# Value sums copied out earlier, and unread full-array products behind every second half of a value block

**Trace summary.** How to read it: one execution, slowest core, us unless ns; L and a number is a source line. 1 busy time by engine, 2 the same in 40 slices (tenths; PEclk the granted TensorE clock), 3 DMA queues, 4 the chain that set the end, 5 groups by cost and what they waited for, 6 DMA issues and landing times. The chain is left out here.

```text
span 1576.0 us, 24659 instructions
## 1 busy us (share of the span) xinstructions
PE 1314.0 (83%) x8443; PEld 735.4 (47%) x8443; DVE 922.8 (59%) x2838; ACT 788.1 (50%) x1543; POOL 519.3 (33%) x476
## 2 busy tenths in 40 slices
PE   3688898899894977853888888998889877999997
PEld 1344444444443646731333333333333235888885
DVE  3557676666654593454767767676777533343543
ACT  1145554455453844422256656556565544555553
POOL 3333552355122563734002303113030003444543
PEclk9976767576555998985568858677687658999998
DMA  4212211220203103432302022020220000000000
GB/s 99 33 29 42 42 20 24 42 42 17 27 2 97 40 0 108 89 67 38 103 16 42 11 32 35 8 42 11 32 38 5 2 7 14 14 13 14 13 20 14
DMA packets 55932, 53.00 MB, mean 34 GB/s; under 512 B 8000, under 2 KB 38720, under 8 KB 55824
## 3 DMA queue, kind: packets, MB, share of 16 engines
q1 hardware_dynamic: 51808, 48.33, 15.7%
q0 software_dynamic: 3696, 2.76, 1.3%
q10 hardware_dynamic: 320, 0.52, 0.1%
HBM read 15.74 MB, written 8.06 MB: 15 GB/s over the span
## 5 line engine op out<-in xcount | busy, mean ns | idle before, releaser
L433 ACT ACTIVATE a_prob<-a_ps_s 128x512 f32<-128x512 f32 (+1 forms) x896 | 465.0, 565 | 418.9 <-PE a_ps_s L505 416.2
L589 DVE TENSOR_REDUCE a_mx<-a_ps_m 128x1 f32<-128x512 f32 x512 | 327.2, 683 | 151.1 <-PE a_ps_m L520 150.2
L542 PE MATMUL a_ps_o<-a_prob,a_vst 128*32 128x256 f32 (+2 forms) x3840 | 365.5, 480 | 45.9 <-ACT a_oT L441 35.3
L520 PE MATMUL a_ps_m<-a_kst,a_qst 24*128 24x512 f32 (+3 forms) x1024 | 348.1, 570 | 46.9 <-DMA a_qst<-a_lo_q 36.9
L505 PE MATMUL a_ps_s<-a_qst,a_kst 25*128 25x512 f32 (+3 forms) x1024 | 309.3, 567 | 31.4 <-DMA a_qst<-a_mrow 22.8
L586 DVE CUSTOM_DVE_ANT_0 a_junk<-a_ps_m,maskw 128x384 f32<-128x384 f32 (+3 forms) x512 | 225.8, 487 | 152.8 <-PE a_ps_m L520 151.8
L505 PEld LDWEIGHTS a_ps_s<-a_qst,a_kst 25*128 25x128 f32 x1024 | 141.6, 238 | 226.9 <-issue 108.8
L520 PEld LDWEIGHTS a_ps_m<-a_kst,a_qst 24*128 24x128 f32 x1024 | 159.4, 239 | 81.7 <-issue 42.1
L542 PEld LDWEIGHTS a_ps_o<-a_prob,a_vst 128*32 128x32 f32 x3840 | 99.4, 130 | 181.6 <-issue 90.8
L371 POOL TENSOR_SCALAR_AFFINE_SELECT a_prob<-a_prob 128x512 f32<-128x512 f32 x128 | 79.5, 634 | 270.4 <-ACT a_prob L433 270.4
L338 POOL TENSOR_TENSOR a_rot_k<-a_rot_k,sin_table 128x512 f32<-128x512 f32 x16 | 20.3, 1270 | 330.6 <-DVE a_rot_k L597 330.6
(11 more groups left out here) (290 smaller groups left out, 1898.6 us busy)
## 6 DMA issues: line engine op xcount, KB each, us to landing
a_kst<-a_hi_k SPq DMA_DIRECT2D x128, 64.0 KB
a_qst<-a_hi_q SPq DMA_DIRECT2D x128, 64.0 KB
f_w<-in_L_ffn_W_dram SPq DMA_DIRECT2D x21, 256.0 KB, 3.5
a_kst<-a_lo_k SPq DMA_DIRECT2D x64, 64.0 KB
a_qst<-a_lo_q SPq DMA_DIRECT2D x64, 64.0 KB
x_tiles<-in_L_attn_x_dram SPq DMA_DIRECT2D x8, 256.0 KB, 4.7
normed_rows_dram<-f_nrm SPq DMA_DIRECT2D x8, 256.0 KB, 2.3
f_hT_hi<-expert_sums_dram SPq DMA_DIRECT2D x4, 512.0 KB, 6.0
```

Of the source, the lines that this page charges most:

```text
L433: act.activation(prob[k][:, i, 0:w], ps_s[g % SB][:, 0:w], ACT.Exp, scale=float(D) ** -0.5)\
L520: last = pe.matmul(ps_m[g % MB][:, col:col + w], qst[r][lo_row:end, t, P * j:P * j + P], kst[r][lo_row:end, t, 0:w], start=True, stop=True)
L542: last = pe.matmul(ps_o[VW * i:VW * i + VW, end - w:end], vst[b % 2][:, j, HG * t + i, :], prob[k][:, i, col + at:col + at + w], start=(j ...
L589: ins = dve.reduce_max(out, bank[:, col:col + w], AX.X)
```

**Old kernel.**

| | whole | first attention, 300 to 400 us | second attention, 1000 to 1100 us | dense part, 1400 to 1576 us |
|---|---|---|---|---|
| span (the profiled run itself took 1577.69 us) | 1576.0 us | 100 | 100 | 176 |
| TensorE busy | 1314.0 us | 93.11 | 90.27 | 164.68 |
| VectorE busy | 922.8 us | 65.05 | 68.61 | 76.41 |
| ScalarE busy | 788.1 us | 51.66 | 58.43 | 91.95 |
| granted TensorE clock | 0.773 | 0.66 | 0.72 | 0.97 |

**Task.**

```python
# first attention: causal, with an output projection
scores = jnp.einsum('bhqd,bhkd->bhqk', Q, K) / math.sqrt(Dh)
scores = jnp.where(causal, scores, jnp.finfo(scores.dtype).min)
attn = jax.nn.softmax(scores, axis=-1)
y = jnp.einsum('bhqk,bhkd->bhqd', attn, V)
...
# second attention: all keys, no projection
attn = jnp.einsum('bhnd,bhmd->bhnm', q, k) * scale
attn = jax.nn.softmax(attn, axis=-1)
out = jnp.einsum('bhnm,bhmd->bhnd', attn, v)
```

**Modification.** The copy of the value sums in the second attention moves from behind exponential 7 to behind exponential 5. In both attentions a helper `warm` is called behind each second half block: it waits until the bank of the next unit's scores is free, as those scores do anyway, and makes four products of 128 rows, 32 columns and 256 moving columns there, on the stacked keys. The scores then overwrite them. `warm` also runs behind a second half that is empty (causal, keys 2 and 3).

```diff
-            self.out_at = 7
+            self.out_at = 5
...
+                def warm(n, u):
+
+                    g = n * U + u + 1
+                    r, t = min(n + 1, G - 1) // NG % 2, min(n + 1, G - 1) % NG
+                    after(pe, s_exp, g - SB + 1)
+                    for i in range(HG):
+                        pe.matmul(ps_s[g % SB][VW * i:VW * i + VW, 0:2 * P], kst[r][:, t, VW * i:VW * i + VW].bitcast(F32),
+                                  kst[r][:, t, 0:2 * P].bitcast(F32), start=True, stop=True)
...
                                 values(n - back, j, half)
+                                if half == 1 and (n, u) != (G - 1, U - 1):
+                                    warm(n, u)
```

**Estimate beforehand.** The prediction took TensorE, at a lowered clock, to bound both attentions. With 461 us instead of 500 in the second and 397 instead of 430 in the first, about -70 us from 1595 gave 1525 us, range 1440 to 1650.

**Outcome.** The kernel now needs 6.0% less time.

The kernel takes 1498.54 us (median of 4 runs, 1494.58 to 1501.69) against 1599.73 us for the kernel before on the same chip (4 runs, 1583.93 to 1609.54). The ratio is 0.9397, 95% interval 0.9317 to 0.9477: 6% faster. The profiled executions differ by less, 1576.0 us of span before and 1500.0 us after, since the profiled run of before, at 1577.69 us, was quicker than all four.

A forecast was written before the change was run, and what follows sets the result against it.

The forecast's parts named there:

- the likeliest case: Both attentions: clock full for about 80% of the time against some 40%, about -70 us from 1595.
- That the clock, not TensorE's occupancy, bounds the stages: Both attentions: TensorE bounds them at clocks of 0.66 and 0.72; a two-unit round takes 1.00 us at full, 1.74 at half.
- That array-filling work brings the clock back: Both attentions: 250 array-filling blocks, 142 to 252 us of TensorE time, keep the clock full about 80%, against some 40%.
- The credit for the gain: Second attention: the earlier copy removes nearly all of 33.7 us of waits; denser array work keeps the clock full.
- The pass at full clock in the second attention: Second attention: about 14.5 us a pass now, 13 with four blocks and without the wait, near VectorE's 11.
- The first attention: First attention: a pass falls from 13.4 us on average to 12.4, so 32 passes take 397 us instead of 430.
- The strongest way to the other side: Both attentions: the clock does not answer, blocks are paid mostly at half, about 1720 us; any slower result had 0.28.

**Why the prediction came out right in its time, and wrong in two of its terms.**

The time lies within the range given, and close to the likeliest case: 1525 us were forecast and 1498.54 measured, a gain of 101 us where 70 were forecast. That the sum came this near is in part luck. Of the forecast gain 39 us belonged to the second attention and 33 to the first; the profiles show 73 and 4, and the two misses offset each other.

The main cause of the measured outcome is the earlier copy of the value sums in the second attention, helped by the unread products there. With the copy alone the kernel took 1528.4 us against 1584.58, ratio 0.9597; with the products alone 1563.66; with both 0.9397 of the kernel before. In the profiles the second attention shrank from 492.7 us to 444.1 with the copy, to 480.6 with the products, to 419.7 with both; the first went from 402.4 to 398.4 with both.

- **That the clock, not TensorE's occupancy, bounds the stages: borne out for the second attention.** With the copy alone the same products there kept TensorE busy for 397.5 us instead of 436.6, at a mean clock of 0.83 instead of 0.72; with both parts the clock is 0.96, and VectorE's share rose from 69 to 82 of 100 us.

- **That array-filling work brings the clock back: borne out as a mechanism.** The products do not stop the falls of the clock; they end them sooner. In stretches of one microsecond of the second attention, the clock was at 0.55 or below in 18 spells before and in 19 with the products alone, but a spell took 14.4 us on average before and 4.9 with them. When the added products had 24 rows instead of 128, in one run that also had the earlier copy, the clock there was 0.72 with TensorE busy 497 of 517 us, and the kernel took 1677.73 us; with 128 rows it was 0.96 with TensorE busy 388 of 420. The Trainium skill, in "TensorE: Matmul & The Clock Gate", section "HAM oscillation — how this bites in real kernels", blames idle gaps between bursts of products for a clock that keeps falling. The traces agree where, in the kernel after, TensorE stands from 1128.8 to 1134.3 us for the row of maxima and the clock falls to half within that pause; but in the run with thin products the clock came up at 916 us and was at half again at 923, though TensorE had stood for only 0.1 us in between, so here the measurement goes beyond that rule.

- **The credit for the gain: mis-sized.** The prediction counted the removed wait as 33.7 us, about 1.5 us each time, and left the clock to the products. Moving the copy alone shortened the second attention by 48.7 us, although TensorE's pauses fell by only 9.5 us net, since 33 us of waits for the row of maxima (which a transfer brings for each pass) came in their place. The rest, 39.2 us, is the higher clock: the spells at 0.55 or below went from 18 to 9, and their sum from 260 us to 147. One fall is seen in the kernel before, by stretches of one microsecond (span, then busy time and count of TensorE, weight loads, VectorE, ScalarE, GpSimd; then clock, DMA share, GB/s):

```profile
901.00:902.00 1.00, 0.43 (x4) 0.12 (x1) 1.00 (x3) 0.87 (x3) 0.00 (x0) 1.00 0.16 65
902.00:903.00 1.00, 0.06 (x4) 0.09 (x8) 0.67 (x2) 0.84 (x2) 0.00 (x0) 1.00 0.19 68
903.00:904.00 1.00, 1.00 (x16) 0.34 (x20) 0.00 (x0) 0.00 (x0) 0.00 (x0) 1.00 0.50 113
904.00:905.00 1.00, 1.00 (x16) 0.59 (x12) 0.93 (x2) 0.96 (x2) 0.00 (x0) 0.94 0.53 68
905.00:906.00 1.00, 1.00 (x12) 0.27 (x9) 1.00 (x3) 1.00 (x3) 0.00 (x0) 0.50 0.59 74
```

  TensorE stands for most of 901 to 903 us; its value block starts at 902.94, right behind ScalarE's copy of 902.23 to 902.83, and at 905 its clock is halved although it is busy again. Not every fall comes from such a pause: the thin products' fall at 923 us had none. With the products alone the waits stayed (39.7 us), and so did the falls, though each was shorter.

- **The pass at full clock in the second attention: right in its number, not in its sum.** 13 us were estimated with the blocks and without the wait; neighbouring passes of the kernel after take 13.14 and 12.84 us. But the prediction's own terms, 14.5 us for the pass as it was, four blocks of 0.57 us and a wait of 1.5 us less, make 15.3, so that 13 came out is luck. Measured at full clock, a pass took 13.4 us before (888.8 to 902.2 us), 12.5 with the copy alone, and 13.1 with both: the four blocks cost 0.6 us a pass there and not 2.3. The stage was forecast at 461 us for 32 passes; 31 took 419.7, because the clock was 0.96 where full speed for 80% of the time, a mean of 0.90, was assumed.

- **The first attention: wrong.** A gain of 33 us was forecast, 4 came, and even these lie within the spread of the profiles (390 to 410 us in three without the products in that stage, 392 and 398 in two with them). The step that failed is that time follows the clock. The clock did rise, from 0.66 to 0.85 over the stage, and TensorE's busy time fell from 362.6 us to 333.2; but its idle time rose from 39.8 us to 65.2. The row of maxima waits in SyncE's queue behind 24 transfers that stack the next batch's keys and queries, 17 us of issues, and faster passes come to it too early: TensorE's wait for it grew from 21.2 us to 41.1 in this stage. The clock fell shortly before the longest wait shown, at 241 to 242 us, and came back only behind it, at 262. With the 8 transfers of low parts left out from batch 2 on, so that the scores used old ones, the wait fell to 6.7 us, the first attention took 336.5 us instead of 398.4, and the kernel 1414.78 us. On that shortened queue the first attention's products are worth 43 us (379.1 us without them). So they were not useless; what they brought was taken back by the wait. The trace of before held the sign: seven waits of up to 4.9 us for that transfer over both attentions.

- **The strongest way to the other side** was that the clock does not answer and the blocks are paid, at 1720 us. The change did not go that way; the kernel with products of 24 rows did, at 1677.73 us.

**What to carry to other kernels.**

When products that use few of the array's rows leave TensorE at half clock, look first for pauses that a reordering removes: moving one copy by two exponentials cost nothing and gave more than half of this gain. Products that nobody reads can pay where they fill the array and the engine behind TensorE has room, but price them at half clock too, and remember that thin products in the same places, with the copy moved as well, made this kernel 93 us slower than before (one run). Before a stage is made faster, read which transfers are due once per batch and how long their queue takes: here that time did not shrink, and became the next wait.

**What the runs showed of the hardware.**

Three things were not expected. With products of 24 rows added, TensorE was busy 497 of 517 us of the second attention and still ran at a mean granted clock of 0.72; with products of 128 rows in their place it was busy 388 of 420 us and had 0.96. Adding 250 blocks of work made TensorE's total busy time fall, from 1314.0 us to 1239.8, as the value blocks, scores and products for the maxima became shorter; these lines of the profile after show the added blocks and the value blocks (busy us, mean ns of one; before, the value blocks had 365.5 and 480):

```profile
L551 PE MATMUL a_ps_o<-a_prob,a_vst 128*32 128x256 f32 (+2 forms) x3840 | 286.6, 387 | 2.9 <-ACT a_oT L441 2.1
...
L465 PE MATMUL a_ps_s<-a_kst 128*32 128x256 f32 x2000 | 169.8, 414 | 0.0
```

And issuing a stacking transfer of 64 KB took SyncE's queue 0.70 us before as after (8 in 5.67 us, 4 in 2.78), so the row of maxima behind 24 of them left 17 us late; at the start of batch 3 in the first attention it was there for the scores 24.9 us behind the first of them.
